# Second graph layer of a GNN: softmax on one row, a scan over weighted rows, division at the eviction

**Trace summary.** One profiled execution on the slowest core, in us unless ns is written; L12 is line 12 of the kernel. 1 busy time (PEld: TensorE's weight loads), 2 busy tenths in 40 slices (PEclk: granted clock), 3 DMA queues, 4 the chain that ended last, 5 costly groups with the idle time before them and its releaser, 6 DMA issues. The chain is left out here.

```text
span 1959.5 us, 26591 instructions
## 1 busy us (share of the span) xinstructions
PE 1604.3 (82%) x8498; PEld 1338.4 (68%) x8498; DVE 1293.6 (66%) x2488; ACT 656.3 (33%) x1137; POOL 905.2 (46%) x1016
## 2 busy tenths in 40 slices
PE   1514788999888996059889989399999999999999
PEld 1412566777666775048778879288788888888888
DVE  7974677776777762378888883365655656556563
ACT  1123444444544432113222222243342433434232
POOL 2435655665556512536666545343434344343430
PEclk9986888998999997559989889699999999999999
DMA  8003223443433311822232211424435353443521
GB/s 182 1 3 89 79 77 77 92 97 73 86 67 89 81 28 45 151 51 74 82 97 82 73 66 65 147 97 145 146 112 177 100 164 121 128 161 104 183 98 65
DMA packets 115615, 188.87 MB, mean 96 GB/s; under 512 B 42376, under 2 KB 73352, under 8 KB 115424
## 3 DMA queue, kind: packets, MB, share of 16 engines
q1 hardware_dynamic: 95712, 109.34, 18.5%
q0 software_dynamic: 19840, 78.75, 15.9%
HBM read 124.97 MB, written 63.06 MB: 96 GB/s over the span
## 5 line engine op out<-in xcount | busy, mean ns | idle before, releaser
L1697 PE MATMUL f_p_row<-w1s,f_hs 128*128 128x384 f32 x1440 | 286.9, 338 | 0.0
L866 PE MATMUL a_p_h<-a_xt,w1s 128*128 128x512 f32 x1080 | 286.2, 413 | 0.0
L1248 PE MATMUL b_p_row<-b_w2s,b_xt 128*128 128x384 f32 x1440 | 280.6, 354 | 6.5 <-DVE b_xt L1180 6.2
L1248 PEld LDWEIGHTS b_p_row<-b_w2s,b_xt 128*128 128x128 f32 x1440 | 264.9, 200 | 8.2 <-DVE b_xt L1180 7.0
L1681 PE MATMUL f_p_h<-f_xt,w1s 128*128 128x512 f32 x1080 | 269.2, 397 | 0.0
L1697 PEld LDWEIGHTS f_p_row<-w1s,f_hs 128*128 128x128 f32 x1440 | 252.6, 188 | 0.0
L866 PEld LDWEIGHTS a_p_h<-a_xt,w1s 128*128 128x128 f32 x1080 | 205.6, 198 | 41.9
L1681 PEld LDWEIGHTS f_p_h<-f_xt,w1s 128*128 128x128 f32 x1080 | 198.5, 188 | 42.7
L1408 POOL DMA_INDIRECT f_raw<-layer,f_stage x80 | 77.6, 970 | 234.9 <-PE f_p_t L1645 232.4
L1533 DVE TENSOR_TENSOR f_xt<-f_p_t,f_xt 128x384 fp32r<-128x384 f32 x160 | 88.6, 554 | 111.4 <-ACT f_xt L1446 111.2
L564 POOL TENSOR_TENSOR a_g<-a_neg_part,a_pos_part 128x512 f32<-128x512 f32 x60 | 78.0, 1300 | 162.6 <-ACT a_neg_part L697 158.0
(11 more groups left out here) (254 smaller groups left out, 2941.0 us busy)
## 6 DMA issues: line engine op xcount, KB each, us to landing
f_x<-in_x_dram SPq DMA_DIRECT2D x80, 384.0 KB, 5.2
out_dram<-f_res SPq DMA_DIRECT2D x80, 384.0 KB, 5.4
layer<-a_rows SPq DMA_DIRECT2D x60, 256.0 KB
layer<-b_rows SPq DMA_DIRECT2D x40, 384.0 KB, 2.3
o_key<-in_dst_dram SPq DMA_DIRECT2D x1, 2500.0 KB, 9.5
o_wraw<-in_L_gnn_W_dram SPq DMA_DIRECT2D x1, 2304.0 KB, 15.2
o_w2raw<-in_L_gnn_W_dram SPq DMA_DIRECT2D x8, 288.0 KB, 17.9
b_weights<-in_L_gnn_W_dram SPq DMA_DIRECT2D x8, 288.0 KB
```

Source lines behind the costliest of these rows:

```text
L866: mm = pe.matmul(out, lhs(x), rhs(y), start=start and i == 0, stop=stop and i == 2, skip_group_check=lint)
L1248: mm = pe.matmul(ROW[u % 4][:, 0:HALF], xt[:, w, x, kk, t * P:(t + 1) * P], w2s[:, y, kk, h * HALF:(h + 1) * HALF], start=kk == 0 and i == ...
L1697: mm = pe.matmul(ROW[u % 3][:, 0:HALF], hs[:, x, m, t * P:(t + 1) * P], s["f2"][:, y, m, cols], start=False, stop=m == FC - 1 and i == 2, ...
```

**Old kernel.**

| instruction | engine | mean us | count |
|---|---|---|---|
| product of transposed row and weight (L1164) | VectorE | 0.684 | 60 |
| segmented scan of a chunk (L1171) | VectorE | 2.191 | 60 |
| low part (L1180) / (L1023) | VectorE / GpSimd | 0.687 / 1.421 | 30 / 30 |
| reciprocal of 512 (L453) | VectorE | 3.341 | 10 |
| leaky ReLU of 512 (L430) | VectorE | 1.860 | 10 |
| normalisation of both rows (L455) | VectorE | 1.212 | 10 |
| copy of a unit out of PSUM (L1108) | ScalarE | 0.476 | 80 |
| bias (L1015) | GpSimd | 2.035 | 40 |
| for size: ScalarE on 128 x 768 in layer 1 (L656) | ScalarE | 1.018 | 80 |

**Reference program.**

```python
def gat_layer(x, W, a_src, a_dst, bias, src, dst, heads, out_c, concat):
    n = x.shape[0]
    h = (x @ W).reshape(n, heads, out_c)
    al_s = jnp.einsum('nhc,hc->nh', h, a_src)
    al_d = jnp.einsum('nhc,hc->nh', h, a_dst)
    e = jax.nn.leaky_relu(al_s[src] + al_d[dst], 0.2)
    m = jax.ops.segment_max(e, dst, num_segments=n)
    ex = jnp.exp(e - m[dst])
    z = jax.ops.segment_sum(ex, dst, num_segments=n)
    alpha = ex / (z[dst] + 1e-16)
    out = jax.ops.segment_sum(h[src] * alpha[:, :, None], dst, num_segments=n)
    return out.reshape(n, heads * out_c) + bias      # layer 2: one head, mean over it

# x: 10000 x 768, 5000 edges (src, dst), all float32
h1 = elu(gat_layer(layernorm(x), W1, ..., heads=8, out_c=96, concat=True))
x = x + gat_layer(h1, W2, ..., heads=1, out_c=768, concat=False)
x = x + moe_ffn(layernorm(x))        # 8 experts of 48 hidden units, the best 2 of each row
```

**Modification.** The softmax of layer 2 runs on one row, with the leaky ReLU on four columns ahead of it, and without the normalisation. Its exponentials and running sums are turned into columns; ScalarE multiplies the gathered rows by the exponential ahead of the transposes. The scan reads the transposed rows straight from PSUM, and takes its start from the last column of its own output, now in six buffers. VectorE makes all low parts, and one instruction per unit divides by the sum, adds the bias and writes the row. GpSimd keeps the gathers; the low parts of the expert weights move from body 8 to body 0.

```diff
@@ -1009,32 +1015,16 @@
                     pool.indirect_dma_start(raw[:, w, j, :], None, d["layer1"],
                                             bass.IndirectOffsetOnAxis(ap=stage[:, w, 4 + j:5 + j], axis=0)).then_inc(raw_in[w], 16)
 
-            def add_bias(g, tiles):
-                for t in tiles:
-                    pool.wait_ge(unit_out, 8 * g + 2 * t + 2)
-                    pool.tensor_tensor(rows[:, t % 2, :], rows[:, t % 2, :], bias[:], ALU.add).then_inc(row_out, 1)
-
             gather(0, 0)
             gather(1, 1)
             pool.wait_ge(w2_hi, 1)
             pool.tensor_tensor(w2s[:, 1, :, :], weights[:], w2s[:, 0, :, :].bitcast(F32), ALU.subtract).then_inc(w2_lo, 1)
-            def low(G, W, kk):
-                pool.wait_ge(hi_out, 6 * G + kk + 1)
-                pool.tensor_tensor(xt[:, W, 1, kk, :], agg[:, kk % 2, :], xt[:, W, 0, kk, :].bitcast(F32),
-                                   ALU.subtract).then_inc(lo_p, 1)
+            gather(2, 0)
 
             def body(g, w, nxt, chain):
-                if nxt:
-                    low(g + 1, 1 - w, 0)
-                    low(g + 1, 1 - w, 1)
-                add_bias(g, [0])
-                if nxt:
-                    low(g + 1, 1 - w, 2)
-                add_bias(g, [1])
                 if not isinstance(g, int) or g < EG - 3:
                     gather(g + 3, 1 - w)
-                add_bias(g, [2, 3])
-                if isinstance(g, int) and g == EG - 2:
+                if isinstance(g, int) and g == 0:
 
                     pool.wait_ge(ffn_hi, 1)
...
-                    pool.tensor_tensor(s["f2"][:, 1, :, :], w2raw, s["f2"][:, 0, :, :].bitcast(F32), ALU.subtract).then_inc(ffn_lo, 1)
-
-            for kk in range(3):
-                low(0, 0, kk)
-            gather(2, 0)
-            pool.wait_ge(bias_in, 16)
+                    for m in range(FC):
+                        ins = pool.tensor_tensor(s["f2"][:, 1, m, :], w2raw[:, m, :], s["f2"][:, 0, m, :].bitcast(F32), ALU.subtract)
+                    ins.then_inc(ffn_lo, 1)
+
             groups(pool, body)
 
 
         @block.sync
         def _(sp):
             def mask_load(g, w):
-                wait(sp, sem["ab"], g - 1)
-                sp.dma_start(mask[:, w, :, :], d["masks"][:, bass.ds(g * GE, GE)].partition_broadcast(HEADS)).then_inc(mask_in[w], 16)
+                wait(sp, shifted, g - 1)
+                sp.dma_start(mask[:, w, :], d["masks"][0:1, bass.ds(g * GE, GE)]).then_inc(mask_in[w], 16)
 
             mask_load(0, 0)
             for h in range(HEADS):
@@ -1074,7 +1062,7 @@
                 if chain:
                     mask_load(g + 2, w)
                 for t in range(TG):
-                    sp.wait_ge(row_out, 4 * g + t + 1)
+                    sp.wait_ge(row_out, 8 * g + 2 * t + 2)
                     sp.dma_start(d["layer2"][bass.ds(g * GE + t * P, P), :], rows[:, t % 2, :]).then_inc(st[t % 2], 16)
 
             groups(sp, body)
@@ -1085,59 +1073,46 @@
 
         @block.scalar
         def _(act):
-            def logit_copy(G):
-                act.wait_ge(lg_done, G + 1)
-                wait(act, sem["ab"], G)
-                act.activation(b["e"][:], LG[0:HEADS, :], ACT.Copy).then_inc(sem["e_out"], 1)
-
             def exps(G):
-                act.wait_ge(sem["x"], G + 1)
-                act.activation(b["x"][:], b["x"][:], ACT.Exp).then_inc(sem["exp"], 1)
-
-            def ab_copy(G):
-                wait(act, agg_done, 6 * G)
-                act.wait_ge(ab_ex, 2 * G + 2)
-                act.activation(ab[:, 0, :], EX[:], ACT.Copy)
-                act.activation(ab[:, 1, :], LG[:], ACT.Copy).then_inc(ab_out, 1)
-
-            def unit_copy(g, u):
-                t, h = u // 2, u % 2
-                act.wait_ge(unit_done, 8 * g + u + 1)
-                if h == 0:
-                    wait(act, st[t % 2], 16 * (2 * g + t // 2))
-                act.activation(rows[:, t % 2, h * HALF:(h + 1) * HALF], ROW[u % 4][:, 0:HALF], ACT.Copy).then_inc(unit_out, 1)
+                act.wait_ge(shifted, G + 1)
+                act.activation(expo[:], expo[:], ACT.Exp).then_inc(exp_done, 1)
+
+            def decay_copy(G, W):
+                wait(act, agg_done, 6 * G - 6)
+                act.wait_ge(ex_done, G + 1)
+                act.activation(decay[:, W, :], EX[:], ACT.Copy).then_inc(decay_out, 1)
+
+            def weigh(G, W):
+                act.wait_ge(cols_out, G + 1)
+                for t in range(TG):
+                    act.activation(raw[:, W, t, 0:D], raw[:, W, t, 0:D], ACT.Copy, scale=cols[:, W, 0, t:t + 1]).then_inc(weighted, 1)
 
             def high(G, W, kk):
                 act.wait_ge(agg_done, 6 * G + kk + 1)
                 wait(act, unit_done, 8 * G - 8)
-                act.activation(xt[:, W, 0, kk, :], agg[:, kk % 2, :], ACT.Copy).then_inc(hi_out, 1)
+                act.activation(xt[:, W, 0, kk, :], agg[:, kk, :], ACT.Copy).then_inc(hi_out, 1)
 
             act.wait_ge(w2_in, 16 * HEADS)
             act.activation(w2s[:, 0, :, :], weights[:], ACT.Copy).then_inc(w2_hi, 1)
-            logit_copy(0)
             exps(0)
-            ab_copy(0)
+            weigh(0, 0)
+            decay_copy(0, 0)
             for kk in range(KC):
                 high(0, 0, kk)
                 if kk == 1:
-                    logit_copy(1)
-                if kk == 2:
                     exps(1)
-            ab_copy(1)
+            weigh(1, 1)
+            decay_copy(1, 1)
 
             def body(g, w, nxt, chain):
                 for u in range(8):
-                    if u >= 1:
-                        unit_copy(g, u - 1)
-                    if nxt and u < KC:
-                        high(g + 1, 1 - w, u)
-                    if chain and u == 2:
-                        logit_copy(g + 2)
-                    if chain and u == 3:
+                    if nxt and 1 <= u <= KC:
+                        high(g + 1, 1 - w, u - 1)
+                    if chain and u == 4:
                         exps(g + 2)
-                unit_copy(g, 7)
-                if chain:
-                    ab_copy(g + 2)
+                    if chain and u == 7:
+                        decay_copy(g + 2, w)
+                        weigh(g + 2, w)
                 if isinstance(g, int) and g == 0:
                     act.wait_ge(ffn_in, 16 * 2 * EXPERTS)
                     for kk in range(KC):
@@ -1153,64 +1128,112 @@
             def logit_columns(G, W):
                 dve.wait_ge(raw_in[W], 64 * (G - W) + 128)
                 wait(dve, lg_done, G - 1)
-                dve.tensor_tensor(lcol[:, W, :, :], raw[:, W, :, D:D + 1].broadcast_to([P, TG, HEADS]),
-                                  dlog[:, W, :].unsqueeze(2).broadcast_to([P, TG, HEADS]), ALU.add).then_inc(lcol_done, 1)
-
-            def scan_chunk(G, kk):
+                dve.tensor_tensor(lsum[:], raw[:, W, :, D], dlog[:, W, :], ALU.add).then_inc(lsum_done, 1)
+                dve.wait_ge(lsum_done, G + 1)
+                dve.scalar_tensor_tensor(lcol[:, W, :], lsum[:], SLOPE, lsum[:], ALU.mult, ALU.max).then_inc(lcol_done, 1)
+
+            def softmax_max(G, W):
+                dve.wait_ge(mask_in[W], 8 * (G - W) + 16)
+                dve.wait_ge(lg_done, G + 1)
+                if not (isinstance(G, int) and G == 0):
+                    dve.wait_ge(z_done, G)
+                    dve.tensor_copy(run_max[:, 0:1], run_max[:, GE:GE + 1]).then_inc(mc, 1)
+                    dve.wait_ge(mc, G)
+                dve.tensor_tensor_scan(run_max[:, 1:GE + 1], mask[:, W, :], LG[0:1, :], run_max[:, 0:1],
+                                       ALU.min, ALU.max).then_inc(m_done, 1)
+                dve.wait_ge(m_done, G + 1)
+                wait(dve, back_done, G)
+                wait(dve, ex_done, G)
+                dve.tensor_tensor(expo[:, 1, :], LG[0:1, :], run_max[:, 1:GE + 1], ALU.subtract)
+                dve.tensor_tensor(expo[:, 0, :], run_max[:, 0:GE], run_max[:, 1:GE + 1], ALU.subtract).then_inc(diff, 1)
+                dve.wait_ge(diff, G + 1)
+                dve.tensor_tensor(expo[:, 0, :], expo[:, 0, :], mask[:, W, :], ALU.min).then_inc(shifted, 1)
+
+            def softmax_sum(G):
+                dve.wait_ge(exp_done, G + 1)
+                if not (isinstance(G, int) and G == 0):
+                    dve.tensor_copy(run_sum[:, 0:1], run_sum[:, GE:GE + 1]).then_inc(zc, 1)
+                    dve.wait_ge(zc, G)
+                dve.tensor_tensor_scan(run_sum[:, 1:GE + 1], expo[:, 0, :], expo[:, 1, :], run_sum[:, 0:1],
+                                       ALU.mult, ALU.add).then_inc(z_done, 1)
+
+            def columns(G, W):
+                dve.wait_ge(back_done, G + 1)
+                wait(dve, weighted, 4 * G - 4)
+                wait(dve, rz_done, 2 * G - 2)
+                dve.tensor_copy(cols[:, W, :, :], LG[:, 0:2 * TG].rearrange("p (n t) -> p n t", n=2)).then_inc(cols_out, 1)
+
+            def reciprocals(G, W):
```

(146 more changed lines are left out.)

**Predicted.** The prediction took VectorE to set layer 2's pace before and TensorE to bind after; 51 us from nine bodies, about 15 from the prologue and 2 from the ending, given as about 69, led to 1892 us, range 1872 to 1914.

**After the run.** New time over old: 0.9653, so faster.

The changed kernel took 1892.67 us (median of 4 runs, 1889.18 to 1895.49) beside 1960.1 us for the kernel before; the ratio is 0.9653, with a 95% interval of 0.9640 to 0.9665. The forecast was 1892, from 1872 to 1914. The profiled execution after has a span of 1893.8 us, 65.7 us under that of before.

A forecast was written before the change was run, and what follows sets the result against it.

The forecast's parts named there:

- a unit at 3.14 us: Layer 2, TensorE: eleven units back to back take 34.59 us, 3.14 each; units make 25.1 us of a body.
- TensorE's work at 30.6 us: Layer 2 body: 25.1 us of units, about 3 of transposes, 2.5 of logits, spread and turning back; TensorE then binds.
- VectorE set the pace before: Layer 2, old kernel: VectorE, busy 34.7 of 40 us, makes TensorE wait through its chain of spread, softmax and scans.
- Bodies of 32 us, nine times 5.7 saved: Layer 2: a body takes about 32 us instead of 37.7, which saves 51 us over nine bodies.
- the late gather: Head of each layer 2 body: the 14.4 us gather starts after the previous body's last transpose; VectorE's wait given 1.5 us.
- The scan gets faster since GpSimd no longer computes beside it: Layer 2, VectorE: most of the scan's slowing from 1.28 to 2.19 us goes, 5.4 us, since GpSimd stops computing beside it.
- VectorE falls to 22 us: Layer 2, per group: VectorE's work comes down from 32.7 us to about 22, after work shed and work gained.
- The prologue: Before layer 2's bodies: without the leaky ReLU beside GpSimd's long subtraction, the reciprocal and the products, about 15 us earlier.
- The ending: End of layer 2: without the bias addition on GpSimd, 2 us more saved.
- The way to a slower kernel: Layer 2: gather, landing and VectorE's queue run serially, evictions hold TensorE's banks; body 41.5 us, time 1978 us; slower: chance 0.03.

**Why the prediction was right.**

The forecast was 1892 us and the time 1892.7. The kernel is faster because VectorE's queue, which made TensorE wait in every body of layer 2, got shorter: from about 33 us of work in a body of 37.7 to 21 in one of 32.1 (busy shares from 900 to 1100 us times the body). In the old kernel, letting the scan read the transposed rows from PSUM and leaving the products out gave by itself 45.8 us, against 67.4 for the whole change. Leaving the softmax unnormalised gave 31.3 alone. Taking bias and low parts from GpSimd gave 10.4 alone, with one low part held for 11.37 us behind a GpSimd subtraction. The parts add up to more than the whole (87.5). One reason is in the traces: all three shortened the same scans, from 2.19 us to 1.27, 1.70 and 1.28. Another, argued and not tried, is that TensorE's own work of about 31 us a body stays.

The waits are only half of what a body gained. Over the seven middle bodies TensorE's idle time went from 4.1 to 1.4 us each, and its own busy time from 33.8 to 31.2. Before, after each wait for the softmax (3.58 us in one body), the granted clock was 0.50 (1.2 GHz) for 6.8 us or more; over these bodies that was 7.6 us each, and 1.9 after. The two products that spread decay and weight show what it cost: 3.5 us a group before, 2.4 with the same instructions in the old kernel with the scan from PSUM, whose granted clock was 0.97 instead of 0.90. The forecast has this gain in it without saying so: it prices a unit at 3.14 us, as in the last group, where the granted clock was full, and so TensorE's work at 30.6 us.

- **VectorE set the pace before.** Right. In the old kernel, with the products out and the scans no longer held, VectorE's work fell by 7.2 us a body (9.6 for the products and the hold, less what others were now held) and the body by 4.4; without the normalisation its work fell by 7.6 and the body by 2.9.
- **Bodies of 32 us, nine times 5.7 saved.** The sum was right (50.7 us, where 51 had been forecast), its spread was not. The seven middle bodies went from 37.9 to 32.6 us and saved 37.1. The first went from 44.8 to 32.8, and its 12.0 us have no term in the forecast: in the old kernel TensorE's spread of the second group, and its wait of 1.74 us for it, lie inside it; in the new one they lie ahead of it. The forecast put TensorE's work at 30.6 us and 1.5 us to the late gather; in the body read in the trace TensorE waited 0.60 us for logits and 0.90 for the running sum.
- **The scan gets faster since GpSimd no longer computes beside it.** The size was right (2.19 to 1.27 us), the reason was not. With GpSimd adding 128 x 768 and 128 x 512 tiles again, the new scan stayed at 1.27 us, the longest at 1.28. In the old kernel, with GpSimd's work in place, an input in PSUM alone brought the scan from 2.19 to 1.27. Either is enough: with two SBUF inputs and GpSimd quiet it took 1.28. The page "SBUF — State Buffer" of the Trainium skill, section "SBUF: two separate sides", says that VectorE and GpSimd share one pair of ports as an exclusive lock, taken by whichever starts first, and that a VectorE instruction with two SBUF inputs needs it against a GpSimd instruction that reads SBUF. The traces agree: beside one GpSimd subtraction of 9.87 us, a difference of 512 elements with an input in PSUM took 0.68 us and one with both inputs in SBUF 9.41. They agree on the start too: with the products back and GpSimd busy, scans that began within 0.1 us of the end of a GpSimd instruction took 1.28 us, those that began 0.5 to 0.9 us before its end 1.59 to 1.97, and additions that GpSimd began beside a running scan 2.2 to 2.4 us instead of 1.5. Beyond what the page says, a hold can outlast one instruction: with GpSimd relieved in the old kernel, one low part was held through seven GpSimd instructions in a row, 11.37 us.
- **VectorE falls to 22 us.** Right (about 21), though the terms named give 23.4: the leaky ReLU was taken at its mean of 1.86 us, which holds one of 9.93, and is 0.94 in the loop; and 2.8 us that also went were not named (six copies of the carried column, the product with and the addition to the sum, the hold on the scan of the maximum). It is no 10 us of room, as a first reading would have it. Putting the products back, 4.1 us, cost 29 to 32 us over the kernel, 3.1 a body. VectorE stands idle at the head of each body until the gather lands, about 6 us, and then has its chunks and the softmax in one row; what is added there makes the running sum late. TensorE then waited up to 3.8 us, and its next three units took 11.96 us at a granted clock of 0.79, where they take 9.80 at 1.00 otherwise.
- **The prologue.** Forecast 15 us, measured 12.2. The leaky ReLU that GpSimd's long subtraction had held for 9.93 us is gone, but the next instruction with two SBUF inputs ran into the same subtraction and was held for 9.41. The hold moved; it was not removed.
- **The ending.** Forecast 2 us, measured 5.3, up to the first instruction of the next stage. The last bias addition on GpSimd was 1.8 us of it; the rest lies between the last row and the next stage, and no run tests its cause.
- **The way to a slower kernel** (gather, VectorE's queue and evictions one after another, 41.5 us a body) did not come about: TensorE never waited for an eviction (0.0 us idle before its units), but the late gather is real. It is what the shorter kernels run into: without the normalisation, the old kernel waited 5.3 us a body for it on VectorE and 3.1 on TensorE.

That the forecast lies within 1 us of the time is luck. Its terms, 51 + 15 + 2, add to 68, and it says 69. The middle bodies gave 37.1 us where seven times 5.7 would be 40, the last body 1.6 instead of 5.7, the prologue 2.8 less than forecast, and the last stage took 2.5 more; the first body, at 12.0 instead of 5.7, and the ending, 3.3 more, made up for most of it.

**What to carry to other kernels.**

Where VectorE reads two SBUF tensors beside a busy GpSimd, look at the spread of one instruction's times (1.28 to 4.54 us here), not at its mean alone: letting one input stay in PSUM takes the hold away without touching GpSimd. When a long GpSimd instruction holds one VectorE instruction, removing that one only hands the hold to the next of its kind. A wait of TensorE can cost more than its own length: here 3.6 us of waiting were followed by 6.8 us at half the granted clock. Idle time of an engine is room only where it lies ahead of the work that others wait for: 4.1 us put into a queue with 10 us idle made the body 3.1 us longer.

**What was not expected of the hardware.**

TensorE's units run a little slower in the new kernel: in the last group, with nothing beside them but evictions, their evictions follow one another every 3.18 us where it was 3.12, both at the full granted clock; over 80 units that would be some 5 us. Moving the eviction to VectorE is not the cause by itself, since the old kernel with bias and low parts on VectorE kept 3.12 us. With the products put back, and two more tiles in SBUF, it was 3.16. Whether the place of the tiles does it was not tried and stays open.
